# Scores in two pairs of PSUM banks, one exponential for a pair, and a ring of three banks in an attention and mixture kernel

## What was changed

Scores get four banks as two pairs. The two parities of a slab lie in neighbouring banks of one pair, and one exponential reads both. A step of 512 or 384 columns has two parts (one for each slab) where it had four; one of 256 or 128 columns has one part where it had two or one (two in the last step). There are 20 parts a unit where there were 39. The ring has three banks. In the prologue the projections of the third unit stand a few chunks later, and its turn banks stay seven.

```diff
-SCORE_BANKS, RING_BANKS = 3, 4
+SCORE_PAIRS, RING_BANKS = 2, 3

 def step_parts(e):
-    w = step_width(e)
-    if w > BANK // 2:
-        return [(p, p + 1, s, s + 1) for s in range(2) for p in range(2)]
-    if w > BANK // 4:
-        return [(0, 2, s, s + 1) for s in range(2)]
-    return [(0, 2, 0, 2)] if e < NSTEP - 1 else [(p, p + 1, 0, 2) for p in range(2)]
+    return [(0, 1), (1, 2)] if step_width(e) > BANK // 2 else [(0, 2)]

-QKV2_AT = [12, 16, 18, 20]
+QKV2_AT = [17, 18, 20, 22]

-        scores = ps("scores", [P, SCORE_BANKS, BANK])
+        scores = ps("scores", [P, SCORE_PAIRS, 2, BANK])
-        EXP_FREE, PV_FREE, U_STORED_FREE, U_TURNED_FREE = SCORE_BANKS, P_RING, 1, QB
+        EXP_FREE, PV_FREE, U_STORED_FREE, U_TURNED_FREE = SCORE_PAIRS, P_RING, 1, QB

 # TensorE, score_step
-                    for c, (parity, slab) in enumerate((p, s) for p in range(p0, p1) for s in range(s0, s1)):
-                        last = nc.tensor.matmul(scores[:, a % SCORE_BANKS, c * w:(c + 1) * w],
-                                                k_t[:, g % 2, slab, parity, kt * P:(kt + 1) * P],
-                                                q_t[:, g % 2, slab, q0:q0 + w], start=True, stop=True,
-                                                skip_group_check=True)
+                    for c, slab in enumerate(range(s0, s1)):
+                        for parity in range(2):
+                            last = nc.tensor.matmul(scores[:, a % SCORE_PAIRS, parity, c * w:(c + 1) * w],
+                                                    k_t[:, g % 2, slab, parity, kt * P:(kt + 1) * P],
+                                                    q_t[:, g % 2, slab, q0:q0 + w], start=True, stop=True,
+                                                    skip_group_check=True)
 # TensorE, slots: the third part stood ahead of the value matmuls, the fourth behind them
                     score_step(n, g, e, 1, 2)
-                    score_step(n, g, e, 2, 3)
...
-                    score_step(n, g, e, 3, 4)
 # ScalarE, exp_step
-                    nc.scalar.activation(prob[:, e % P_RING, p0:p1, s0:s1, 0:w],
-                                         scores[:, a % SCORE_BANKS, 0:many * w].rearrange("p (a s w) -> p a s w", a=p1 - p0, w=w),
+                    nc.scalar.activation(prob[:, e % P_RING, :, s0:s1, 0:w],
+                                         scores[:, a % SCORE_PAIRS, :, 0:(s1 - s0) * w].rearrange("p a (s w) -> p a s w", w=w),
                                          ACT.Exp).then_inc(exp_done, 1)
```

More of the change, by code:

```diff
@@ L49, in step_is_diagonal @@
     return kt >= KPB * qb
-SCORE_BANKS, RING_BANKS = 3, 4
+SCORE_PAIRS, RING_BANKS = 2, 3
 def step_parts(e):
-    w = step_width(e)
-    if w > BANK // 2:
-        return [(p, p + 1, s, s + 1) for s in range(2) for p in range(2)]
-    if w > BANK // 4:
-        return [(0, 2, s, s + 1) for s in range(2)]
-    return [(0, 2, 0, 2)] if e < NSTEP - 1 else [(p, p + 1, 0, 2) for p in range(2)]
+    return [(0, 1), (1, 2)] if step_width(e) > BANK // 2 else [(0, 2)]
 PART0 = [sum(len(step_parts(x)) for x in range(e)) for e in range(NSTEP + 1)]
 NPART = PART0[NSTEP]
-assert NPART % SCORE_BANKS == 0
+assert NPART % SCORE_PAIRS == 0
 DIAG0 = [sum(step_is_diagonal(x) for x in range(e)) for e in range(NSTEP + 1)]
@@ L166, in attention @@
         rden = sb("rden", [P, KPB, HG])
-        scores = ps("scores", [P, SCORE_BANKS, BANK])
+        scores = ps("scores", [P, SCORE_PAIRS, 2, BANK])
         u_ps = ps("u_ps", [P, BANK])
         ring = [ps(f"ring{i}", [P, BANK]) for i in range(RING_BANKS)]
-        turn_banks = [*ring, *(scores[:, i, :] for i in range(SCORE_BANKS))]
+        turn_banks = [*ring, *(scores[:, i, j, :] for i in range(SCORE_PAIRS) for j in range(2))]
         bank_of = {}
@@ L415, in score_step @@
                     pe.wait_ge(max_rows[qb], ROW_INC * (n + 1))
-                for i, (p0, p1, s0, s1) in list(enumerate(step_parts(e)))[first:end]:
+                for i, (s0, s1) in list(enumerate(step_parts(e)))[first:end]:
                     a = PART0[e] + i
                     pe.wait_ge(exp_done, NPART * n + a + 1)
-                    for c, (parity, slab) in enumerate((p, s) for p in range(p0, p1) for s in range(s0, s1)):
-                        last = nc.tensor.matmul(scores[:, a % SCORE_BANKS, c * w:(c + 1) * w],
-                                                k_t[:, g % 2, slab, parity, kt * P:(kt + 1) * P],
-                                                q_t[:, g % 2, slab, q0:q0 + w], start=True, stop=True,
-                                                skip_group_check=True)
+                    for c, slab in enumerate(range(s0, s1)):
[4 more added lines that the diff above has]
+                                                    skip_group_check=True)
                     last.then_inc(scores_ready, 1)
@@ L631, in exp_step @@
                     act.wait_ge(pv_done, NSTEP * n + e + 1)
-                for i, (p0, p1, s0, s1) in list(enumerate(step_parts(e)))[first:end]:
+                for i, (s0, s1) in list(enumerate(step_parts(e)))[first:end]:
                     a = PART0[e] + i
-                    many = (p1 - p0) * (s1 - s0)
                     act.wait_ge(scores_ready, NPART * n + a + 1)
-                    nc.scalar.activation(prob[:, e % P_RING, p0:p1, s0:s1, 0:w],
-                                         scores[:, a % SCORE_BANKS, 0:many * w].rearrange("p (a s w) -> p a s w", a=p1 - p0, w=w),
+                    nc.scalar.activation(prob[:, e % P_RING, :, s0:s1, 0:w],
+                                         scores[:, a % SCORE_PAIRS, :, 0:(s1 - s0) * w].rearrange("p a (s w) -> p a s w", w=w),
                                          ACT.Exp).then_inc(exp_done, 1)
@@ L659, in slots @@
                     exp_step(n, e, 1, 2)
-                    exp_step(n, e, 2, 3)
-                    exp_step(n, e, 3, 4)
                     if e < 2 and n1:
```

## What the kernel has to compute

```python
x = x + attn(layernorm(x))        # x: 4 x 1024 x 256, float32
x = x + ffn(layernorm(x))         # 8 experts that share wi and wo, LoRA, top-2 gate

# attn: 16 heads of 16, q and k normalised per head (gain, bias), causal
q, k, v = (split_heads(x @ W.T) for W in (Wq, Wk, Wv))
q, k = layernorm(q, gq, bq), layernorm(k, gk, bk)
scores = where(causal, einsum('nhld,nhmd->nhlm', q, k), -1e30)
out = einsum('nhlm,nhmd->nhld', softmax(scores), v)
return merge_heads(out) @ Wo.T + bo
```

## Where the time went without the edit

| | before |
|---|---|
| time, median of three runs | 1139.67 us (1138.38 to 1147.0) |
| span of the profiled execution | 1141.3 us |
| TensorE busy | 1059.7 us (93%), 7040 matmuls |
| ScalarE busy | 701.2 us (61%), 1448 instructions |
| VectorE busy | 691.3 us (61%), 1380 instructions |
| GpSimd busy | 405.6 us (36%), 406 instructions |
| TensorE busy from 140 to 700 us | 540.6 of 560 us |
| exponentials of the scores | 624, 327.8 us |
| score matmuls | 768, 251.5 us |
| row maxima (VectorE) | 590, 363.7 us |

### One profiled run, no edit

The page is one execution under the profiler, slowest core; times in us unless marked ns, Lnnn a source line. Parts: engine busy times, 40 slices in busy tenths (PEclk is TensorE's granted clock), DMA queues, the critical chain, the costliest instruction groups (busy, mean ns, idle before and its releaser), DMA issues. The chain is left out here.

```text
span 1141.3 us, 21805 instructions
## 1 busy us (share of the span) xinstructions
PE 1059.7 (93%) x7040; PEld 771.9 (68%) x7040; DVE 691.3 (61%) x1380; ACT 701.2 (61%) x1448; POOL 405.6 (36%) x406
## 2 busy tenths in 40 slices
PE   2789899998989999889999999985999999999997
PEld 2675566665656666556666666543888888888886
DVE  7576856656676566485665666636455555555542
ACT  2457678676766786667867868764444445445443
POOL 4234415324243253241533533213233333333332
PEclk9699999999989999899999999997999999999999
DMA  1001000001000000100000000003001101101000
GB/s 69 1 2 39 2 2 3 2 2 41 2 1 2 2 3 2 40 2 1 3 2 2 21 1 21 2 2 134 38 1 57 55 0 55 55 0 55 19 15 24
DMA packets 9445, 22.27 MB, mean 20 GB/s; under 512 B 2048, under 2 KB 3712, under 8 KB 9088
## 3 DMA queue, kind: packets, MB, share of 16 engines
q1 hardware_dynamic: 9344, 21.00, 5.2%
HBM read 12.60 MB, written 4.19 MB: 15 GB/s over the span
## 5 line engine op out<-in xcount | busy, mean ns | idle before, releaser
L895 DVE TENSOR_REDUCE maxima<-ring 128x1 f32<-128x512 f32 (+3 forms) x590 | 363.7, 657 | 199.9 <-PE ring L398 197.8
L636 ACT ACTIVATE prob<-scores 128x512 f32<-128x512 f32 (+2 forms) x624 | 327.8, 572 | 114.9 <-PE scores L420 112.1
L420 PE MATMUL scores<-q_t,k_t 128*128 128x512 f32 (+3 forms) x768 | 251.5, 392 | 9.1 <-issue 7.3
L398 PE MATMUL ring<-k_t,q_t 128*128 128x512 f32 (+3 forms) x744 | 237.9, 376 | 7.6 <-DVE maxima L895 7.3
L771 POOL TENSOR_SCALAR_AFFINE_SELECT prob<-prob 128x512 f32<-128x512 f32 x128 | 81.4, 636 | 347.1 <-ACT prob L636 346.1
L420 PEld LDWEIGHTS scores<-q_t,k_t 128*128 128x128 f32 x768 | 128.0, 193 | 101.8 <-ACT prob L636 76.0
L437 PE MATMUL u_ps<-prob,v_one 128*32 128x512 f32 (+3 forms) x1536 | 164.5, 501 | 0.4 <-ACT u_sb L608 0.2
L398 PEld LDWEIGHTS ring<-k_t,q_t 128*128 128x128 f32 x744 | 136.9, 196 | 37.1 <-DVE maxima L895 25.9
L1418 POOL TENSOR_TENSOR h<-h 128x512 f32<-128x512 f32 x64 | 83.0, 1297 | 214.2 <-ACT h L1340 214.2
L1544 DVE TENSOR_TENSOR h_lo<-h,h_hi 128x512 fp32r<-128x512 f32 x64 | 54.5, 851 | 124.1 <-ACT h_hi L1347 124.1
L1336 ACT ACTIVATE h<-h_ps,bias_in 128x512 f32<-128x512 f32 x64 | 44.0, 688 | 107.3 <-PE h_ps L1234 107.3
(11 more groups left out here) (192 smaller groups left out, 2013.7 us busy)
## 6 DMA issues: line engine op xcount, KB each, us to landing
q_t<-max_t SPq DMA_DIRECT2D x256, 2.0 KB
y_dram<-y_sb SPq DMA_DIRECT2D x16, 256.0 KB, 2.0
a_in<-attn SPq DMA_DIRECT2D x7, 512.0 KB, 3.2
f_x_in<-x_dram SPq DMA_DIRECT2D x7, 512.0 KB, 3.9
x_work<-x_dram SPq DMA_DIRECT2D x3, 1024.0 KB, 5.1
x_work<-x_dram SPq DMA_DIRECT2D x3, 512.0 KB, 3.4
w_in_raw<-w_in_dram SPq DMA_DIRECT2D x1, 1024.0 KB, 5.0
w_out_raw<-w_out_dram SPq DMA_DIRECT2D x1, 1024.0 KB, 7.3
```

The lines of the kernel that those rows point to most:

```text
L398: last = nc.tensor.matmul(out, a, k, start=t == 0, stop=t == len(todo) - 1, skip_group_check=True)
L420: last = nc.tensor.matmul(scores[:, a % SCORE_BANKS, c * w:(c + 1) * w], k_t[:, g % 2, slab, parity, kt * P:(kt + 1) * P], q_t[:, g % 2, s ...
L636: nc.scalar.activation(prob[:, e % P_RING, p0:p1, s0:s1, 0:w], scores[:, a % SCORE_BANKS, 0:many * w].rearrange("p (a s w) -> p a s w", a= ...
L895: nc.vector.tensor_reduce(maxima[qb][:, slot - KPB * qb, h0:h0 + many], bank(where, "max", m)[:, 0:many * w].rearrange("p (s w) -> p s w", ...
```

## Timing with the edit

The edit cost 2.2% of the run time.

| | before | changed |
|---|---|---|
| time, median (range) | 1139.03 us of 4 runs (1137.2 to 1147.0) | 1166.86 us of 4 runs (1165.32 to 1170.74) |
| ratio | | 1.0223, 95% interval 1.0172 to 1.0274 |
| span of the profiled execution | 1141.3 us | 1169.0 us |
| last value matmuls of the attention start at | 775.2 us | 803.0 us |
| exponentials of the scores | 624, 327.8 us | 320, 294.5 us |

The changed kernel is slower by 27.8 us, and all of it arises before the attention ends (27.8 us between the two starts of the last value matmuls, in the kernel before at 775 us and not near 760); the mixture behind it takes as long as it did. Both kernels make 608 maxima, 38 a unit and not 39; 590 and 585 are those from the ring, and the other 18 and 23 were made in the prologue in banks of the scores.

What follows compares the result with a forecast made beforehand. TensorE was taken to set the attention stage's pace, stopped by score banks and ring banks in PSUM. A ring loss of 18 us less a score gain of 6 us gave +12 us: 1151 us, range 1122 to 1178 us.

Steps and rivals of the forecast that it cites:

- Both terms of the prediction: TensorE's waits in attention: 18 us lost on PSUM ring banks, 6 us gained on waits for score exponentials.
- the net: Whole kernel: ring loss less score gain, +12 us, forecast 1151 us; chance of slower by over 1% 0.42.
- the price of the ring bank: TensorE's ring waits for VectorE: each grows by up to one reduction, about 0.64 us; 25 us, of which 18 us taken.
- 39 waits for VectorE: Weight loads for ring tiles waiting on VectorE, 20.6 + 10.0 us before; with growth they would add 25 us.
- The gain on the scores: Weight loads of the scores waited 63.3 us for exponentials, mostly hidden; a tenth, 6 us, taken as gained.
- the joined start: ScalarE: joining two exponentials saves about 0.07 us where they run back to back, some 22 us of ScalarE in all.
- a fourth bank: Score banks in PSUM: four in place of three give a little more slack; no separate size given.
- less work for ScalarE decides nothing: ScalarE: 304 of 624 exponentials go, some 22 us saved, but ScalarE is not what ends most waits.
- most of the wait for exponentials is worth no time: Score weight loads: the 63.3 us wait is mostly hidden behind running probability-value matmuls; only 6 us counted.
- the ring outweighs the scores: Attention stage: 18 us lost at the ring against 6 us gained at the scores.
- the strongest way to the other side: Exponential waits are real stalls, half of 63.3 us returns, ring waits hardly grow: about 1115 us; faster by over 1% 0.29.

## Afterwards

### Why the prediction had the side right and the size wrong

**The main cause.** The fourth bank of the ring is what the kernel lost. With the ring cut to three banks and nothing else of the change in the loop, the kernel before took 1186.33 us, 1.0378 (1.0346 to 1.0410) times its time, 43.5 us more. The pairs give some 16 us of that back (43.5 - 27.8), and 27.8 us stay. Both terms of the prediction were too small by about the same factor (18 us for 43.5, 6 us for 13 to 16), and that kept the net on the right side; nothing in its working tied the two sizes together, so this is luck.

**The step that failed: the price of the ring bank.** The prediction counted 39 waits for VectorE, let each grow by one reduction (0.64 us), which makes 25 us, and took 18 us of it. Measured alone the bank is worth 43.5 us. What was mis-sized is the unit of a wait.

- TensorE does not wait for one reduction but for all that VectorE, in its own order, does first. Over 15 units the ring of three alone lost 39.7 us, and 20.2 of them lie in three units, the ones in which VectorE normalises and splits x for the next batch. In the units without this work the loss is mostly the reductions': halving the columns that each of them reads takes the changed kernel's loss from 1.22 to 0.45 us a unit. In the three units the same cut leaves 13.7 us where 11.4 stood.
- The longest wait there, 3.31 us with a ring of three, comes while VectorE normalises x for 3.43 us. But the kernel before stands there for 2.55 us too, one tile later, so that this place holds only 4.5 of the 20.2 us. More, 8.5 us, arises at two tiles 15 to 20 us later, which wait 1.13 and 2.03 us with three banks and not at all with four: VectorE first idles until ScalarE has read a tile of turned x, and takes its own part of it, before the reduction that frees the bank. This chain is read from the timeline; no run took the work on x away. The order in which the banks are taken may play a part in it: with that order made a strict turn, the changed kernel's loss in the three units fell from 11.4 to 4.5 us in the trace, and its time from 1166.86 to 1162.63 us, with intervals that overlap.
- The clock is a small part. After TensorE had been busy for 0.29 of 3 us, its granted clock was 0.50 for the next 6.5 us, that is 1.2 of 2.4 GHz, but the kernel before has that dip too. Over the 15 units the clock stood at half for 6.8 us more than before, which can have cost 3.4 us at most.

With the ring alone cut, the named waits on the maxima grew by 14.1 us (47.4 to 61.5), and those on a reader in ScalarE by 8.6 (0.6 to 9.2). With the clock that leaves some 14 of the 39.7 us that none of these rows holds, and that stays open.

**The gain on the scores.** The prediction took a tenth of the 63.3 us that weight loads waited for exponentials, 6 us, and gave as its reasons the joined start and a fourth bank. The size is too small and both reasons fall. With a ring of three, one exponential per bank and four score banks the kernel took 1185.65 us, as with three score banks (1186.33): there the bank brings nothing. With the changed kernel's pairs but two exponentials for each, it took 1170.22 us against 1166.86: the joined start saves ScalarE 18 us of busy time and the kernel nothing that its intervals show. What is left, some 13 us, comes with the grouping: all of a step's scores stand ahead of the value matmuls, and TensorE and ScalarE signal each other 20 times a unit, not 40. Most of it was won in the three units with work on x: 8.8 of the 13.1 us from four single banks to the changed kernel, and 10.7 of the 11.2 us to the pairs with two exponentials. Whether the order of the scores, the fewer signals or the two banks given back together does it was not tried apart.

**What held.** That less work for ScalarE decides nothing: the busy time of the exponentials fell by 33.3 us in a kernel that became slower. That most of the wait for exponentials is worth no time: it fell by 54.7 us from single banks to pairs with two exponentials, for some 13 us of time. But hiding is only a part of the reason, as 27.3 us of that wait came back as waits at the ring. And that the ring outweighs the scores, so that the net is a loss; the strongest way to the other side asked for ring waits that hardly grow.

The Trainium skill ("ScalarE: Activation LUTs", section "What ACT_TABLE_LOAD costs") gives an activation with immediate scale and bias 186 ns plus 0.833 ns a column, and back-to-back ones an overlap of about 93 ns. Estimates from it are 612 ns for 512 columns and 1039 for 1024; the traces agree for the first (608 ns) and roughly for the second (1018 ns) and the overlap (72 ns: 608 less the 536 of five in a row). It also says, in "Perfetto Trace Analysis", section "Optimization Strategy", that a gap that repeats on the engine that should be saturated can mean too little PSUM for the next tile; the 2.03 us wait at the stacked q, which comes with the ring of three at the same place of three batches, is such a gap.

### What to carry to other kernels

Banks of PSUM that are shared out among streams should be priced by what their reader does between two releases, not by the time of one release: here the ring's fourth bank was worth 43.5 us, half of it in the three units in which VectorE had other work, while a fourth bank for the scores, beside a ring of three, was worth nothing. A long wait is not its own price: look first whether the kernel before stands at the same place, a tile later. A wait that goes in one row may come back in another: of 54.7 us at the scores, 27.3 came back at the ring. When the number of banks changes, the order in which they are taken should be tried again. Before joining instructions, try the new grouping with the old instructions: here no gain of the joined instruction could be measured.

### What the runs showed of the hardware

A stop of TensorE can be followed by a stretch at half clock. With the ring of three the granted clock was 1.00 up to and through a stretch of 3 us with 0.29 us of matmuls, then 0.50 for 6.5 us and 0.96 after that, although TensorE was busy again for nearly all of that time. The kernel before shows it too (0.50 from 323 to 327 us, behind a stretch with 0.76 of 3 us busy). It does not come each time: in the kernel before TensorE was busy for 1.11 of 3.2 us from 135.3 to 138.5 us, and the clock stayed at 1.00 behind it.

An exponential that reads two neighbouring banks took no longer than one that reads a single bank: 597 ns for 512 columns (256 in each bank) in the changed kernel, beside 608 ns for 512 columns of one bank in the kernel before. One of 1024 columns over two banks took 1018 ns.

The 3.43 us for which VectorE normalises x, in the second run of four, are mostly one instruction. Three of the four took 0.40 us each, and one, of the same shape, 2.47 us; it lies almost wholly beside an instruction of GpSimd that takes 2.52 us (`qk<-qk,gains`, from 318.55 us in the kernel before), and ends 0.15 us after it. This is so in all three units, before and after the change. That GpSimd holds it up fits these times, but no run moved either.
